# Diagonal score tiles of one causal attention sharing PSUM pairs: five turns of the ring per stage in place of eight

## The chip, the cores and the metric

The kernel runs on one core of one Trainium2 chip. The metric is the device time of one execution in microseconds (us): the median of three runs of the kernel before is 929.94 us (927.1 to 929.98). Beside it stands one execution taken by the hardware profiler, from which all rows below are read.

## The reference, cut to what matters

The program computes four layers in a row on a sequence of 2048 tokens with 256 features. The change touches only the first, a causal attention with 16 query heads and 4 key heads of 16 features each:

```python
q = q * cos + rotate_half(q) * sin          # (b, t, 16 heads, 16)
k = k * cos + rotate_half(k) * sin          # (b, t, 4 heads, 16)
attn = jnp.einsum('bikgd,bjkd->bkgij', qg, k) * scale
causal = jnp.tril(jnp.ones((t, t), dtype=bool))
attn = jnp.where(causal, attn, jnp.finfo(dt).min)
p = jax.nn.softmax(attn.astype(jnp.float32), axis=-1).astype(dt)
out = jnp.einsum('bkgij,bjkd->bikgd', p, v).reshape(b, t, H * D)
```

After it come a feed-forward layer with a Hadamard transform, a mixing along the features with decay matrices, and a layer of eight experts, each with its layer norm and its residual.

## The kernel before

**Stages.** Attention is done in 16 stages. Stage s takes the block of 512 queries `qb = s // 4` and the key head `g = s % 4` with its four query heads. Each stage computes the scores twice. First with queries along the partitions, to find each query's maximum (`max`); then, the maximum folded into the queries, with keys along the partitions, to exponentiate them (`exp`) into `pexp`, from which the product with the values (`pv`) is accumulated in the PSUM tensor `o_ps`.

**Tiles and the ring.** A tile covers one pair of heads `pr` (0 or 1), 128 rows and up to 512 columns for each of the two heads: up to 1024 float32 columns, one PSUM pair of two banks. A `max` tile is one query tile t of 128 and one key block c of 512; an `exp` tile is one key tile kt of 128 and the 512 queries. There are three such pairs, `pair0` to `pair2`, and every `max` and every `exp` takes the next one in turn (a turn of the ring). TensorE fills a pair, after the turn three places earlier has been read (`score_pair`, lines 862 to 871); VectorE then reads a `max` pair with one `tensor_reduce` (line 751), ScalarE an `exp` pair with one `activation` (line 830). On the diagonal a tile is narrower: 128, 256, 384 or 512 columns for each head, since what lies beyond the diagonal isn't computed, and four more matmuls of 128 columns add the triangle of the mask (lines 942 and 944, 960 and 962). So a stage has 8 * qb full tiles and 8 diagonal ones of each kind, and before the change each of these has a pair to itself: 320 `max` and 320 `exp` over all stages. The last stage does its two pairs of heads one after the other.

**What sets the order.** `attention_plan` (line 98) writes down one list of items, which all engines follow. For each `exp` of stage s it adds as many `max` of the next stages as keep pace (`issue_maxima`, line 113), `LEAD` = 4 tiles beyond the stage's own. When all `max` of a stage are issued, `max_end` (three short VectorE operations, lines 763 to 768) folds the maxima into the queries, and two exponentials later `qmT` transposes these queries. Side work stands at fixed indices of the stage's exponentials, through the helper `at` (line 135): `oT` (the output's transpose), `aT` and `y` (the output projection of a finished block), `xT`, `qkv` and `rope` (queries, keys and values of the next block; the four `rope` of block 1 run on VectorE, later ones on GpSimd), `qT` (queries of stage s + 2) and `kT`. All these pass through one PSUM bank, `misc`, one after the other, and most are copied out by ScalarE. `kT` transposes the keys of the next block into `kstack`, from which SyncE then issues four DMAs into `kz` (line 512); the first `max` of the next block's first stage waits for them (semaphore `kz_loaded`, line 932). For block 1 the two `kT` stand ahead of exp(2,0) and exp(2,1), for block 2 ahead of exp(6,6) and exp(6,8).

**Buffers.** An exponential is written into one of six `pexp` buffers, and waits until the `pv` of six exponentials earlier is done. A `pv` is planned one group of tiles late.

Of the kernel before, what the change touches and what calls it, by code (L numbers as in the profile page):

```python
# [30 lines left out]
P = 128  # L31
# [4 lines left out]
TB = 4  # L36
# [46 lines left out]
def max_tiles(s):  # L83

    qb = s // G
    tiles = [(t, pr, c, B if c < qb else (t + 1) * P)
             for t in range(TB) for pr in range(2) for c in range(qb + 1)]
    return tiles if heads_at_once(s) == R else sorted(tiles, key=lambda x: x[1])


def exp_tiles(s):

    qb, hs = s // G, heads_at_once(s)
    return [(kt, pr, max(kt - TB * qb, 0) * P)
            for h in range(R // hs) for kt in range(TB * qb + TB) for pr in range(h, h + hs // 2)]


def attention_plan():
# [31 lines left out]
    for s in range(NS):  # L130
        qb, g = divmod(s, G)
        n = len(exp_tiles(s))
        side = {}
# [8 lines left out]
        if s + 2 < NS:  # L142
            at(n // 2 - 2, ("qT", s + 2))
# [34 lines left out]
        for i in range(n):  # L178
# [13 lines left out]
            if (2 * i + 2) % heads_at_once(s) == 0:  # L192
                waiting.append(("pv", s, (2 * i + 2) // heads_at_once(s) - 1))
# [122 lines left out]
def sandwich_kernel(nc, a, out):  # L316
# [9 lines left out]
    pv_of = [pv_no[("pv", s, 2 * i // heads_at_once(s))] for s in range(NS) for i in range(len(exp_tiles(s)))]  # L326
# [12 lines left out]
    with ExitStack() as ctx:  # L339
# [395 lines left out]
        def vector_stage1(dve, link, items):  # L735
            for it in items:
# [10 lines left out]
                elif kind == "max":  # L747
                    s, i = it[1:]
                    t, pr, c, w = max_tiles(s)[i]
                    dve.wait_ge(S["max_full"], max_no[it] + 1)  # L750
                    nc.vector.tensor_reduce(pmax[s % 2][:, R * t + pr:R * t + pr + 3:2, c],  # L751
                                            pair[score_no[it] % 3][:, :, 0:w], AX.X, ALU.max
                                            ).then_inc(S["max_read"], 1)
# [38 lines left out]
        def scalar_stage1(act, items):  # L792
            cp = lambda o, i: nc.scalar.activation(o, i, ACT.Copy)
            for it in items:
# [28 lines left out]
                elif kind == "exp":  # L823
                    s, i = it[1:]
                    c0 = exp_tiles(s)[i][2]
# [4 lines left out]
                    nc.scalar.activation(pexp[n % PEXP][:, :, c0:B], pair[score_no[it] % 3][:, :, c0:B], ACT.Exp,  # L830
# [27 lines left out]
        def tensor_stage1(pe, items):  # L858
# [22 lines left out]
            for it in items:  # L881
# [41 lines left out]
                elif kind == "max":  # L923
                    s, i = it[1:]
                    qb, g = divmod(s, G)
                    t, pr, c, w = max_tiles(s)[i]
# [7 lines left out]
                    diag = c == qb  # L934
                    if it == ("max", 0, 0):
                        pe.wait_ge(S["ld_swap"], 96)
                    for j, rows in enumerate(row_halves):
                        m = mm(ps[:, j, 0:w], qt[s % 2][rows, P * t:P * (t + 1)], kz[rows, g, pr, B * c:B * c + w],  # L938
                               start=True, stop=not diag)
                    if diag:  # L940
                        for j, rows in enumerate(row_halves):
                            mm(ps[:, j, w - P:w], ident_b[rows, :], mask_q[rows, :], start=False, stop=False)
                        for j, rows in enumerate(row_halves):
                            m = mm(ps[:, j, w - P:w], swap_i[rows, :], swap_q[rows, :], start=False, stop=True)
                    m.then_inc(S["max_full"], 1)
                elif kind == "exp":
                    s, i = it[1:]
                    qb, g = divmod(s, G)
                    kt, pr, c0 = exp_tiles(s)[i]
                    half = pr if heads_at_once(s) < R else 0  # L950
                    if kt == 0 and pr == half:
                        pe.wait_ge(S["misc_drained"], misc_no[("qmT", s, half)] + 1)
                    ps = score_pair(it)
                    diag = kt >= TB * qb
                    for j, rows in enumerate(row_halves):
                        m = mm(ps[:, j, c0:B], kz[rows, g, pr, P * kt:P * (kt + 1)], qmt[(s + half) % 2][rows, c0:B],  # L956
                               start=True, stop=not diag)
                    if diag:
# [633 lines left out]
```

## Time and profile before

| | us |
|---|---|
| median of three runs | 929.94 (927.1 to 929.98) |
| the profiled execution | 926.36 |
| its span, first to last instruction | 924.5 |

| engine | busy us | share |
|---|---|---|
| TensorE (PE) | 754.1 | 82% |
| VectorE (DVE) | 625.2 | 68% |
| ScalarE (ACT) | 516.7 | 56% |
| GpSimd (POOL) | 399.2 | 43% |

The shares are averages over two halves with different limits: attention fills the first 480 us or so, the other layers the rest. They have to be read stretch by stretch. The span leaves 1.86 us of the profiled execution outside it.

### The profile page before, as it was taken

The page shows a single profiled execution, that of the slowest core. Times are in us where ns is not written, and L with a number is a line of the kernel's source. Part 1 is how long each engine was busy: PE and PEld are TensorE (multiplying, and loading weights), DVE is VectorE, ACT ScalarE, POOL GpSimd, SP SyncE. Part 2 cuts the span into 40 slices and gives each one's busy share as a digit, 9 for nine tenths or more (in the row PEclk, how much of TensorE's full clock was granted, in tenths as well). Part 3 has the DMA queues.
Part 4 walks back from the last instruction along what each step waited for, and adds up shares of the span by engine and source line. Part 5 has one row for each costly group of instructions (what it writes and reads, how often), then busy time and mean ns, then how long its engine had stood idle before and what let it go on. Part 6 is the DMA issues. An engine that isn't in the chain of part 4 may idle for free.

```text
span 924.5 us, 13795 instructions
## 1 busy us (share of the span) xinstructions
PE 754.1 (82%) x5252; PEld 473.9 (51%) x5252; DVE 625.2 (68%) x1150; ACT 516.7 (56%) x727; POOL 399.2 (43%) x445
## 2 busy tenths in 40 slices
PE   1577777677877677877788998899989999999994
PEld 0333333232322222222236876688778778778883
DVE  7788797989979989898606556667764574452211
ACT  1356587657877667777893644445534433443322
POOL 4103577108810313000003665467567666756763
PEclk9889799989979989899999998999999999999998
DMA  3001100100010000100000010031111011011000
GB/s 102 23 2 24 46 1 10 61 1 1 24 24 25 1 1 1 46 1 1 1 1 1 24 46 23 0 138 46 46 47 46 23 46 46 23 47 46 23 0 23
DMA packets 20785, 25.30 MB, mean 27 GB/s; under 512 B 3280, under 2 KB 19152, under 8 KB 19696
## 3 DMA queue, kind: packets, MB, share of 16 engines
q1 hardware_dynamic: 20720, 24.43, 8.4%
q8 instruction: 41, 0.67, 0.3%
q14 instruction: 24, 0.20, 0.1%
HBM read 20.17 MB, written 2.16 MB: 24 GB/s over the span
## 4 chain that ended last, share of the span: by engine, by line
PE 45%; DVE 33%; ACT 12%; issue 6%; POOL 3%; DMA 0%; ACTq 0%; POOLq 0%; DVEq 0%
DVE pmax L751 20%; ACT pexp L830 7%; PE pair L1453 5%; PE pair L1455 5%; PE pair L1454 5%; PE pair L1416 3%; PE pair L1418 3%; PE pair L1417 3%; PE pair L956 3%; PE pair L938 3%; PE pair L1447 2%; PE pair L1448 2%; PE tail L976 2%; PE tail L1486 1%; DVE dtmp L701 1%
## 5 line engine op out<-in xcount | busy, mean ns | idle before, releaser
L751 DVE TENSOR_REDUCE pmax<-pair 128x2 f32<-128x1024 f32 (+3 forms) x320 | 325.8, 1060 | 49.8 <-PE pair L938 31.6
L830 ACT ACTIVATE pexp<-pair 128x1024 bf16<-128x1024 f32 (+3 forms) x320 | 278.4, 897 | 94.3 <-PE pair L962 56.7
L1290 DVE TENSOR_TENSOR act<-act,pair 128x512 f32<-128x512 f32 x96 | 65.8, 686 | 186.4 <-ACT act L1203 186.2
L1134 POOL TENSOR_TENSOR hid<-act,hid 128x512 fp32r<-128x512 f32 x96 | 125.4, 1307 | 133.1 <-ACT hid L1175 133.1
L956 PE MATMUL pair<-qmt,kz 64*128 64x512 bf16 (+3 forms) x640 | 122.8, 381 | 48.9 <-DVE pmax L751 43.0
L938 PE MATMUL pair<-kz,qt 64*128 64x512 bf16 (+3 forms) x640 | 122.8, 381 | 46.8 <-ACT pexp L830 24.7
L1175 ACT ACTIVATE hid<-act 128x512 fp32r<-128x512 f32 x96 | 60.5, 630 | 142.9 <-POOL act L1163 120.5
L1163 POOL TENSOR_TENSOR act<-act,wb 128x512 f32<-128x512 f32 x64 | 88.4, 1381 | 46.7 <-DVE act L1290 46.7
L649 POOL TENSOR_TENSOR sdb<-veb,half 128x4 bf16<-128x4 bf16 x12 | 12.3, 1024 | 222.4 <-DVE veb L693 222.4
L1203 ACT ACTIVATE act<-pair 128x512 f32<-128x512 f32 x96 | 57.0, 593 | 69.6 <-PE pair L1455 39.8
L956 PEld LDWEIGHTS pair<-qmt,kz 64*128 64x128 bf16 x640 | 31.5, 95 | 124.9 <-DVE pmax L751 81.5
L938 PEld LDWEIGHTS pair<-kz,qt 64*128 64x128 bf16 x640 | 32.5, 97 | 95.5 <-ACT pexp L830 61.1
L976 PE MATMUL tail<-pexp,v 128*32 128x512 bf16 (+3 forms) x640 | 67.5, 375 | 5.3 <-ACT pexp L830 4.6
L1416 PE MATMUL pair<-hid,wd 128*128 128x512 f32 x128 | 50.7, 396 | 2.5 <-POOL hid L1134 2.5
L1447 PE MATMUL pair<-X,w 128*128 128x512 f32 x128 | 52.3, 408 | 0.0
L1448 PE MATMUL pair<-X,w 128*128 128x512 f32 x128 | 51.4, 401 | 0.0
L1453 PE MATMUL pair<-X,wgate 128*128 128x512 f32 x128 | 50.6, 396 | 0.0
L1418 PE MATMUL pair<-hid,wd 128*128 128x512 f32 x128 | 49.9, 390 | 0.0
L1454 PE MATMUL pair<-X,wgate 128*128 128x512 f32 x128 | 49.9, 390 | 0.0
L1455 PE MATMUL pair<-X,wgate 128*128 128x512 f32 x128 | 49.9, 390 | 0.0
L1455 PE MATMUL pair<-X,wup 128*128 128x512 f32 x128 | 49.9, 389 | 0.0
L1417 PE MATMUL pair<-hid,wd 128*128 128x512 f32 x128 | 49.8, 389 | 0.0
(203 smaller groups left out, 1408.0 us busy)
## 6 DMA issues: line engine op xcount, KB each, us to landing
wb<-router_rows SPq DMA_DIRECT2D x8, 1024.0 KB, 4.7
stage<-in_wg SPq DMA_DIRECT2D x8, 256.0 KB, 2.7
stage<-in_wu SPq DMA_DIRECT2D x8, 256.0 KB, 2.9
stage<-in_wd SPq DMA_DIRECT2D x8, 256.0 KB, 5.0
out_x<-x SPq DMA_DIRECT2D x4, 512.0 KB, 2.9
kz<-kstack SPq DMA_DIRECT2D x12, 128.0 KB, 2.4
x<-in_x SPq DMA_DIRECT2D x4, 256.0 KB, 3.4
stage<-in_w1t SPq DMA_DIRECT2D x2, 512.0 KB, 3.9
```

Source lines behind the costliest of these rows:

```text
L751: nc.vector.tensor_reduce(pmax[s % 2][:, R * t + pr:R * t + pr + 3:2, c], pair[score_no[it] % 3][:, :, 0:w], AX.X, ALU.max).then_inc(S["ma ...
L830: nc.scalar.activation(pexp[n % PEXP][:, :, c0:B], pair[score_no[it] % 3][:, :, c0:B], ACT.Exp, scale=DH ** -0.5).then_inc(S["exp_done"], 1)
L938: m = mm(ps[:, j, 0:w], qt[s % 2][rows, P * t:P * (t + 1)], kz[rows, g, pr, B * c:B * c + w], start=True, stop=not diag)
L956: m = mm(ps[:, j, c0:B], kz[rows, g, pr, P * kt:P * (kt + 1)], qmt[(s + half) % 2][rows, c0:B], start=True, stop=not diag)
L976: m = mm(o_ps[HP * r:HP * (r + 1), c0:B], v[:, kt, HP * g:HP * (g + 1)], pexp[(n + k) % PEXP][:, i, c0:B], start=(kt == 0), stop=(kt == TB ...
L1134: g.tensor_tensor(hid[n % 3][1][:], act_s[n % 3][:], hid[n % 3][0][:].bitcast(F32), ALU.subtract).then_inc(S["lo_done"], 1)
L1163: g.tensor_tensor(act_s[n % 3][:], act_s[n % 3][:], wb[e // 4][:, e % 4, :], ALU.mult).then_inc(S["scaled"], 1)
L1416: mm(acc[:, c, :], whi, hi[:], start=(u == 0), stop=False)
L1418: m = mm(acc[:, c, :], wlo, hi[:], start=False, stop=last)
L1453: mm(ps, whi, xhi, start=(c == 0), stop=False)
L1454: mm(ps, whi, xlo, start=False, stop=False)
L1455: m = mm(ps, wlo, xhi, start=False, stop=(c == KC - 1))
```

## The change

A diagonal tile may now consist of two pieces that lie side by side in one pair. Of the eight diagonal `max` tiles, the two of t = 3 (512 columns for each head) stay alone; for each pair of heads, t = 2 (384) and t = 0 (128) share one; the two of t = 1 (256 each) share one: five turns. The `exp` tiles do the same with kt. Full tiles now come first and diagonal ones last, in `max` as they did in `exp`. The number of matmuls and their widths stay the same. VectorE reads a pair of two pieces with two `tensor_reduce`, or with one where both pieces have the same t. ScalarE reads all 1024 columns with one `activation`. `pv` is grouped anew by `pv_groups`: in a stage of all heads the last two groups hold the four tiles of (k0+1, k0+3) and the one of k0+2. There are now 273 `max` and 273 `exp` in place of 320 each. Since a stage has 8 * qb + 5 exponentials and no longer 8 * qb + 8, side work whose index lies beyond the end is put at the last exponential (`min(i, n - 1)`), and `qT` follows the new middle.

```diff
 def max_tiles(s):
     qb = s // G
-    tiles = [(t, pr, c, B if c < qb else (t + 1) * P)
-             for t in range(TB) for pr in range(2) for c in range(qb + 1)]
-    return tiles if heads_at_once(s) == R else sorted(tiles, key=lambda x: x[1])
+    whole = heads_at_once(s) == R
+    tiles = []
+    for prs in ((0, 1),) if whole else ((0,), (1,)):
+        tiles += [[(t, pr, c, B, 0)] for t in range(TB) for pr in prs for c in range(qb)]
+        tiles += [[(TB - 1, pr, qb, B, 0)] for pr in prs]
+        tiles += [[(2, pr, qb, 3 * P, 0), (0, pr, qb, P, 3 * P)] for pr in prs]
+        tiles.append([(1, pr, qb, 2 * P, 2 * P * k) for k, pr in enumerate(prs)])
+    return tiles
...
+        tiles += [[(kt, pr, 0, 0)] for kt in range(k0 + 1) for pr in prs]
+        tiles += [[(k0 + 1, pr, P, 0), (k0 + 3, pr, 3 * P, 3 * P)] for pr in prs]
+        tiles.append([(k0 + 2, pr, 2 * P, 2 * P * k) for k, pr in enumerate(prs)])
...
+def pv_groups(s):
+    groups, have = [], []
+    pairs = heads_at_once(s) // 2
+    for i, tile in enumerate(exp_tiles(s)):
+        have.append(i)
+        if sum(len(exp_tiles(s)[k]) for k in have) == pairs * len({p[0] for k in have for p in exp_tiles(s)[k]}):
+            groups.append(have)
+            have = []
...
         def at(i, *items):
-            assert i < n
             for it in items:
-                side.setdefault(i, []).append(it)
+                side.setdefault(min(i, n - 1), []).append(it)
...
         if s + 2 < NS:
-            at(n // 2 - 2, ("qT", s + 2))
+            at(max(n // 2 - 2, 1), ("qT", s + 2))
...
+                    if len(pieces) == 2 and pieces[0][0] == pieces[1][0]:
+                        t, _, c, w, _ = pieces[0]
+                        ins = nc.vector.tensor_reduce(
+                            pmax[s % 2][:, R * t:R * t + R, c].rearrange("p (j k) -> p j k", j=2),
+                            ps[:, :, 0:2 * w].rearrange("p j (k n) -> p j k n", k=2), AX.X, ALU.max)
+                    else:
+                        for t, pr, c, w, at in pieces:
+                            ins = nc.vector.tensor_reduce(pmax[s % 2][:, R * t + pr:R * t + pr + 3:2, c],
+                                                          ps[:, :, at:at + w], AX.X, ALU.max)
...
-                    nc.scalar.activation(pexp[n % PEXP][:, :, c0:B], pair[score_no[it] % 3][:, :, c0:B], ACT.Exp,
+                    nc.scalar.activation(pexp[n % PEXP][:, :, 0:w], pair[score_no[it] % 3][:, :, 0:w], ACT.Exp,
```

TensorE in stage 6, the stage in which the keys of block 2 are brought in. Before, from the second `kT` (L909) on; L956, L960 and L962 fill an `exp` turn, L938, L942 and L944 a `max` turn, L976 is `pv`. The first `max` of stage 8, which waits for the keys, stands 26 rows behind the `kT`, after five `exp` turns:

```order
L909 MATMUL tail<-ident_b,ktok 128x128 x8
L956 MATMUL pair<-qmt,kz 128x512 x2
L960 MATMUL pair<-mask_k,ident_b 128x128 x2
L962 MATMUL pair<-swap_k,swap_i 128x128 x2
L938 MATMUL pair<-kz,qt 128x512 x2
L956 MATMUL pair<-qmt,kz 128x512 x2
L960 MATMUL pair<-mask_k,ident_b 128x128 x2
L962 MATMUL pair<-swap_k,swap_i 128x128 x2
```

The same place now (L953 is `kT`, L1001 to L1007 fill `exp`, L983 to L989 fill `max`):

```order
L953 MATMUL tail<-ident_b,ktok 128x128 x8
L1001 MATMUL pair<-qmt,kz 128x512 x2
L1005 MATMUL pair<-mask_k,ident_b 128x128 x2
L1007 MATMUL pair<-swap_k,swap_i 128x128 x2
L983 MATMUL pair<-kz,qt 128x256 x2
L987 MATMUL pair<-mask_q,ident_b 128x128 x2
L989 MATMUL pair<-swap_q,swap_i 128x128 x2
L983 MATMUL pair<-kz,qt 128x256 x2
L987 MATMUL pair<-mask_q,ident_b 128x128 x2
L989 MATMUL pair<-swap_q,swap_i 128x128 x2
L1001 MATMUL pair<-qmt,kz 128x512 x2
L1005 MATMUL pair<-mask_k,ident_b 128x128 x2
```

The first `max` of stage 8, which waits for the keys, follows two rows later: after two `exp` turns and one `max` turn in place of five and four. In stage 2, where block 1 is brought in, one `exp` turn lies between in place of four.

The same engine at the end of the exponentials of stage 6, before (one of the eight diagonal turns, the full `max` beside it, and the first row of the next diagonal turn):

```order
L956 MATMUL pair<-qmt,kz 128x384 x2
L960 MATMUL pair<-mask_k,ident_b 128x128 x2
L962 MATMUL pair<-swap_k,swap_i 128x128 x2
L938 MATMUL pair<-kz,qt 128x512 x2
L956 MATMUL pair<-qmt,kz 128x384 x2
```

and now, one turn of two pieces:

```order
L1001 MATMUL pair<-qmt,kz 128x384 x2
L1005 MATMUL pair<-mask_k,ident_b 128x128 x2
L1007 MATMUL pair<-swap_k,swap_i 128x128 x2
L1001 MATMUL pair<-qmt,kz 128x128 x2
L1005 MATMUL pair<-mask_k,ident_b 128x128 x2
L1007 MATMUL pair<-swap_k,swap_i 128x128 x2
L983 MATMUL pair<-kz,qt 128x512 x2
```

A turn is filled by twice as many matmuls, and no turn with few columns is left.

VectorE in stage 0 now (L591 to L605 is one `rope`, L795 a reduction). Before, at least one reduction stood between any two of the four `rope`; now the last three follow each other, and this is the last of them:

```order
L591 TENSOR_TENSOR qkv<-qkv,bqkv 128x384
L595 TENSOR_TENSOR rot<-qkv,cos 128x320
L596 TENSOR_TENSOR rot<-qkv,sin 128x20x8
L598 TENSOR_TENSOR rot<-qkv,sin 128x20x8
L600 TENSOR_TENSOR qtok<-rot 128x16x16
L604 TENSOR_TENSOR ktok<-rot 128x4x16 x4
L605 COPY v<-qkv 128x4x16
L795 TENSOR_REDUCE pmax<-pair 128x2 x2
L790 TENSOR_REDUCE pmax<-pair 128x4
```

The operations are the same as before; only their order against the reductions moved.

## Rows read from the trace of the kernel before

**Rows 1.** The page: TensorE and VectorE in 40 slices, tenths busy.
```profile
PE   1577777677877677877788998899989999999994
DVE  7788797989979989898606556667764574452211
```

**Rows 2.** Busy time by stretch: start:end length, busy us (instructions) of each engine, clock.
```profile
37.95:65.97 28.02, 19.11 (x224) 10.48 (x224) 20.81 (x65) 14.96 (x23) 0.00 (x0) 0.76 0.00 1
65.97:76.89 10.92, 8.72 (x136) 5.35 (x136) 7.53 (x13) 8.79 (x13) 0.00 (x0) 1.00 0.22 51
76.89:190.93 114.04, 81.78 (x910) 36.48 (x908) 99.98 (x144) 73.77 (x99) 60.43 (x109) 0.93 0.08 24
190.93:324.55 133.62, 101.74 (x942) 38.26 (x942) 119.29 (x137) 98.76 (x120) 48.47 (x66) 0.92 0.05 13
324.55:454.18 129.63, 99.24 (x868) 35.80 (x868) 114.18 (x146) 99.95 (x118) 11.86 (x13) 0.91 0.03 9
454.18:480.00 25.82, 20.09 (x150) 6.44 (x148) 1.36 (x7) 25.25 (x30) 0.00 (x0) 1.00 0.00 1
560.00:924.00 364.00, 336.75 (x1563) 273.86 (x1561) 183.06 (x403) 148.53 (x253) 222.61 (x201) 0.97 0.11 40
```

**Rows 3.** VectorE from 76.89 to 454.18 by groups: busy, mean ns, idle before.
```profile
L751 DVE TENSOR_REDUCE pmax<-pair 128x2 f32<-128x1024 f32 (+3 forms) x288 | 300.5, 1086 | 39.8 <-PE pair L938 31.6 <-PE pair L944 6.3
```

**Rows 4.** Reductions and full exponentials by form, over the span.
```profile
L751 DVE TENSOR_REDUCE pmax<-pair 128x2 f32<-128x1024 f32 x224 | 265.5, 1220 | 36.9 <-PE pair L938 31.6 <-PE pair L944 3.9
L751 DVE TENSOR_REDUCE pmax<-pair 128x2 f32<-128x768 f32 x32 | 30.4, 954 | 7.8 <-PE pair L944 7.6
L751 DVE TENSOR_REDUCE pmax<-pair 128x2 f32<-128x512 f32 x32 | 21.7, 686 | 5.0 <-PE pair L944 4.7
L751 DVE TENSOR_REDUCE pmax<-pair 128x2 f32<-128x256 f32 x32 | 13.1, 416 | 0.1
L830 ACT ACTIVATE pexp<-pair 128x1024 bf16<-128x1024 f32 x224 | 221.5, 1025 | 49.0 <-PE pair L956 34.4 <-PE pair L962 12.2
```

**Rows 5.** VectorE in order of time: start, length, what, idle before.
```profile
31.98 5.93 DVE L751 TENSOR_REDUCE pmax<-pair 128x2 f32<-128x256 f32 x8
...
128.05 1.99 DVE L751 TENSOR_REDUCE pmax<-pair 128x2 f32<-128x1024 f32 x2 [0.46 <-PE pair L938]
...
309.12 15.40 DVE L751 TENSOR_REDUCE pmax<-pair 128x2 f32<-128x1024 f32 x14 [0.23 <-PE pair L938]
```

**Rows 6.** Three of the stretches of single stages, columns as in rows 2.
```profile
98.52:123.19 24.67, 20.36 (x188) 9.03 (x188) 19.80 (x33) 17.58 (x24) 11.62 (x17) 0.77 0.13 43
224.89:253.90 29.01, 22.71 (x220) 8.31 (x220) 26.96 (x30) 22.93 (x27) 24.30 (x46) 0.94 0.07 19
324.55:366.30 41.75, 32.46 (x274) 11.74 (x274) 37.42 (x48) 32.20 (x37) 10.44 (x10) 0.88 0.00 1
```

**Rows 7.** TensorE at 63.55 to 64.26, columns as in rows 5: how a pair is filled.
```profile
63.55 0.34 PE L956 MATMUL pair<-qmt,kz 64*128 64x384 bf16 x2
...
63.84 0.38 PE L938 MATMUL pair<-kz,qt 64*128 64x512 bf16 x2
```

**Rows 8.** Stages 2 and 6 in order of time: second kT, DMAs, wait.
```profile
70.50 0.62 PE L909 MATMUL tail<-ident_b,ktok 128*128 128x128 bf16 x8 [0.41 <-ACT kstack L793]
...
76.77 0.39 PE L938 MATMUL pair<-kz,qt 64*128 64x512 bf16 x2 [0.53 <-DMA kz<-kstack]
...
157.86 0.62 PE L909 MATMUL tail<-ident_b,ktok 128*128 128x128 bf16 x8
...
159.56 2.54 SPq L512 DMA_DIRECT2D kz<-kstack  x4
164.02 0.39 PE L938 MATMUL pair<-kz,qt 64*128 64x512 bf16 x2 [0.16 <-DMA kz<-kstack]
```

**Rows 9.** TensorE after a long wait, columns as in rows 5.
```profile
95.15 0.39 PE L938 MATMUL pair<-kz,qt 64*128 64x512 bf16 x2 [2.31 <-DVE pmax L751]
96.28 0.61 PE L938 MATMUL pair<-kz,qt 64*128 64x512 bf16 x2 [0.74 <-DVE pmax L751]
```

More of the change, by code:

```diff
@@ L85, in max_tiles, with exp_width @@
     qb = s // G
-    tiles = [(t, pr, c, B if c < qb else (t + 1) * P)
-             for t in range(TB) for pr in range(2) for c in range(qb + 1)]
-    return tiles if heads_at_once(s) == R else sorted(tiles, key=lambda x: x[1])
-def exp_tiles(s):
-    qb, hs = s // G, heads_at_once(s)
-    return [(kt, pr, max(kt - TB * qb, 0) * P)
-            for h in range(R // hs) for kt in range(TB * qb + TB) for pr in range(h, h + hs // 2)]
+    whole = heads_at_once(s) == R
[6 more added lines that the diff above has]
+    return tiles
+def exp_tiles(s):
+    qb = s // G
+    k0 = TB * qb
+    whole = heads_at_once(s) == R
+    tiles = []
+    for prs in ((0, 1),) if whole else ((0,), (1,)):
+        tiles += [[(kt, pr, 0, 0)] for kt in range(k0 + 1) for pr in prs]
+        tiles += [[(k0 + 1, pr, P, 0), (k0 + 3, pr, 3 * P, 3 * P)] for pr in prs]
+        tiles.append([(k0 + 2, pr, 2 * P, 2 * P * k) for k, pr in enumerate(prs)])
+    return tiles
+def exp_width(tile):
+    return sum(B - c0 for _, _, c0, _ in tile)
+def pv_groups(s):
[6 more added lines that the diff above has]
+            have = []
+    assert not have
+    return groups
 def attention_plan():
@@ L191, in attention_plan @@
                 plan.append(later.pop(0)[1])
-            if (2 * i + 2) % heads_at_once(s) == 0:
-                waiting.append(("pv", s, (2 * i + 2) // heads_at_once(s) - 1))
+            ended = [j for j, group in enumerate(groups) if group[-1] == i]
+            if ended:
+                waiting.append(("pv", s, ended[0]))
                 if len(waiting) > 1:
@@ L925, in tensor_stage1 @@
                     qb, g = divmod(s, G)
-                    t, pr, c, w = max_tiles(s)[i]
                     if i == 0:
@@ L948, in tensor_stage1 @@
                     qb, g = divmod(s, G)
[L949 to L952, printed above, removed]
+                    half = exp_tiles(s)[i][0][1] if heads_at_once(s) < R else 0
+                    pe.wait_ge(S["misc_drained"], misc_no[("qmT", s, half)] + 1)
                     ps = score_pair(it)
[L954 to L958, printed above, removed]
[L959 to L962 removed]
+                    for kt, pr, c0, at in exp_tiles(s)[i]:
+                        diag = kt >= TB * qb
+                        edge = slice(at, at + P)
+                        for j, rows in enumerate(row_halves):
+                            m = mm(ps[:, j, at:at + B - c0], kz[rows, g, pr, P * kt:P * (kt + 1)],
+                                   qmt[(s + half) % 2][rows, c0:B], start=True, stop=not diag)
+                        if diag:
+                            for j, rows in enumerate(row_halves):
+                                mm(ps[:, j, edge], ident_b[rows, :], mask_k[rows, :], start=False, stop=False)
+                            for j, rows in enumerate(row_halves):
+                                m = mm(ps[:, j, edge], swap_i[rows, :], swap_k[rows, :], start=False, stop=True)
                     m.then_inc(S["exp_full"], 1)
```

46 lines of the change are left out of this document (22 added, 24 removed).

## The prediction, made before the changed kernel ran

> **What bounds the kernel now.** I read the slices first. VectorE stands at 7 to 9 tenths in the first 19 slices and TensorE at 7 or 8; from slice 24 on TensorE stands at 9 [rows 1]. The stretches say it in us: from 560 on TensorE is busy 336.75 of 364.00, and nothing of that half is changed. Of the 416.5 us from 37.95 to 454.18 VectorE is busy 20.80 + 7.54 + 99.98 + 119.29 + 114.18 = 361.8 [rows 2]. Only from 454.18 to 480 does ScalarE lead, with 25.25 of 25.82. So attention is a VectorE stream with 54.4 us of idle time: 10.6 in the first stages, then 14.1, 14.3 and 15.4 [rows 2]. Of what lies behind 76.89, 39.8 us stand in front of reductions, and TensorE's filling of a pair ended 37.9 of it [rows 3]. The gain can come from shorter VectorE work or from that idle time, and from nowhere else.
>
> **VectorE's own work.** Columns stay. A reduction costs 416, 686, 954 and 1220 ns for 256, 512, 768 and 1024 columns [rows 4]. In 15 stages two of 686 become one of 1220, 152 ns less each. But back to back they overlap: eight diagonal reductions, 6.55 us by those means, took 5.93, so 0.08 of each is hidden [rows 4, 5]. That leaves 0.07 us, times 15: **-1.1 us** (bounds -2.3 and 0). That a read of four dimensions keeps its rate is assumed. The Trainium skill ("VectorE: DVE Perf Modes", section "The TRN2 errata — SBUF-src ops pay a fixed extra latency per instruction") gives a PSUM reading of 120 cycles beside its elements at 0.96 GHz, so 15 x 125 ns = 1.9 us would be saved, an estimate from that page. The trace puts less at stake, as the eight in a row show, and the sum goes by the trace.
>
> **The idle time between 76.89 and 454.18.** When nothing disturbs, the ring feeds VectorE without gap: 14 reductions in 15.40 us [rows 5]. After each start of a stage it doesn't: 0.46 us idle, then two reductions, in 1.99 us [rows 5], and so on for ten turns. There the turns are paced by the exponentials beside them (1.02 us for a full one [rows 4] and more) and by copies of side work, and a short reduction (0.42 or 0.69) leaves VectorE with nothing to do for the rest of its turn. Before, the short ones of t = 0 and 1 stood in this stretch; now full ones do. In eight such turns the mean reduction was 0.885 us where qb = 1 and 1.02 where qb is 2 or 3, and is 1.22 now: 2.7 or 1.6 us more work done in the same time per stage [rows 4]. It can't exceed the stage's idle time: 4.87 of 24.67 in the stage from 98.52, 2.05 of 29.01 in that from 224.89, 4.33 of 41.75 in that from 324.55 [rows 6]. Taking the smaller of the gain and half of the idle time in quiet stages, I get 4.2 for three stages with qb = 1, 5.0 for four with qb = 2 and 5.5 for four with qb = 3: -14.7 us. Bounds: -43.8 (all idle time there) and 0.
>
> Against it stand the turns of two pieces, three `max` and three `exp` per stage. A piece of 384 columns with its mask is filled in 0.29 us at full clock (63.55 to 63.84 [rows 7]); a second piece, which has fewer columns, adds 0.24 by my estimate before the reader may begin. With three pairs in the ring a third of this shows: 0.08 x 6 x 11 stages = +5.3 (bounds 0, since VectorE may be covered by the turn before, and 15.8, all of it). In stage 4 `qkv` stands twice in a row and waits for a copy: +0.5. **Together -8.9 us.** ScalarE's saving (fewer activations) costs or brings nothing where VectorE leads.
>
> **The first stages, to 76.89.** Here 24 pairs of turns become 15, and 10.6 us are idle. Up to the end of stage 2's maxima, at 65.97, VectorE is busy 20.8 of 28.0 us [rows 2]; with 1.2 us in each reduction it waits less for fills, and three `rope` in a row keep it busy too. I take half of the 7.2 idle back: -3.8 with the merged reductions (bounds -7.2 and 0). Then comes the first cost. Stage 4's first `max` waits for the keys. Before, four turn pairs lay between the second `kT` and it, and yet it waited 0.53 us [rows 8]. Now one `exp` turn lies between. From the fill of the pair with `kT` to the keys' use it takes 76.77 - 70.50 = 6.3 us [rows 8], whatever else is done. But the maxima that used to fill this time aren't lost, they are done before: VectorE has nothing left of stage 3, and in front of the second `kT` stands `qT`, whose copy adds 0.6 and a place in ScalarE's queue. Counted from the end of stage 2's maxima I get 14.7 us to that `max` in place of 10.8: +3.9. **Together +0.1 us** (bounds -7.2, if the ring gains and the wait stays hidden, and +5, the whole 6.3 less one reduction).
>
> **Stage 6.** The same path: `kT` at 157.86, copied and its DMAs issued at 159.56, `max` at 164.02 after 0.16 of waiting: 6.2 us [rows 8]. Before, four full reductions of stage 7, 4.5 us, stood behind that `kT` and hid the path; now one, 1.2 us, is left. VectorE will stand idle some 3.3 us. In return it has done the others before `kT`, partly in time in which it now waits. I take 1.4 of the 3.3 us as won back so: **+1.9 us** (bounds 0 and +5). The Trainium skill ("DMA: Bandwidth & Descriptors", section "Anatomy of one DMA — SWDGE (gpsimd) path") puts one transfer at about 2.0 us fixed plus its bytes; from the first issue this would be an estimated 2.3 us where the trace has 4.46 to the landing of four. By the page the two stalls would be about 2 us shorter each; the trace decides.
>
> After a wait of 2.31 us TensorE's fills went from 0.39 to 0.61 us, its clock from 2.4 to 1.2 GHz [rows 9]. Both stalls are longer than that wait: **+1.0 us** for both, an estimate of four fills, 0.22 longer each (bounds 0 and 4).
>
> **Sum**: -1.1 - 8.9 + 0.1 + 1.9 + 1.0 = **-7.0 us**. The profiled execution would take 926.36 - 7.0 = 919.4. It lies 3.6 below the median of the runs, 929.94; against that median the change gives 922.9, and I forecast 923.
>
> **The rivals.**
>
> *The ring only trades (within 0.3%).* VectorE's gaps after a stage's start may come from the side work alone, whose copies occupy ScalarE and `misc` whatever the reduction's width; then half of the 14.7 is missing, and two-piece turns take their 5.3 and more. For it: the quiet stage from 224.89 has only 2.05 idle [rows 6]. Sum -7.0 + 7.3 = +0.3: 930. Against it: the 0.46 idle at 128.05 [rows 5] stands in a stretch without side work but the output's copy.
>
> *The keys' wait decides (slower).* Place: first `max` of stages 4 and 8. Each exposes the whole 6.2 less one reduction, 5.0, and TensorE then fills at half clock. If the maxima done earlier bring nothing, because the stretch before is paced by ScalarE, the two cost 10 + 2 in place of my net 3.9 + 1.9 + 1.0, so 5.2 more; with the 7.3 of the rival above missing too the sum is +5.5: 935. It decides once both stalls exceed 4 us and the later stages give back under 5.
>
> *Turns set the time (much faster).* If a turn of the ring costs the same whatever its width, 47 of 320 fewer pairs give more: in the first stages the whole 7.2 with no loss after it, and behind them the 14.7 without the price of two pieces. -1.1 - 7.2 - 14.7 + 0.5 + 1.9 + 1.0 = -19.6: 910.
>
> *The change doesn't do what it says*: it does; both kinds have 273 turns in the plan.
>
> **How the numbers follow.** Forecast 0.50 (its own range 919 to 927), ring only trades 0.20, keys' wait 0.15, turns set the time 0.15. This kernel's measurement tells 0.3%, 2.8 us, from no change: below 927.1 is faster, above 932.7 slower. Faster takes 0.48 of the forecast and 0.15 of the last, and 0.02 of the trade: 0.65; slower 0.15 and 0.01 of others: 0.16; same 0.19. A range that leaves out 2 in 10 goes from 914 to 933.
>
> **What would show each step.** VectorE's reductions: 305 in place of 320, some 2 us less busy, the 15 merged ones at 1.22 us. Its idle time in the ramps of stages 8 to 14 down by a third. TensorE at the first `max` of stages 4 and 8 waiting 3 us or more for the keys' DMA, and its clock at half behind. Stages 0 to 3 neither shorter nor longer. ScalarE's exponentials 273, and less busy without effect. I am wrong if reductions of two pieces are preceded by gaps over 0.3 us each, or if the second half, from `max_end` of the last stage on, differs by over 1 us.

## The result, and the profile after

The changed kernel takes **912.7 us** (median of four runs, 911.5 to 915.8) where the kernel before, run beside it, takes 929.55. The ratio is 0.983, 95% interval 0.980 to 0.986. The forecast was 923, and its range ended at 914: the sign was right, the size was not. The profiled execution takes 913.6 us with a span of 911.7, against 926.36 and 924.5 before, so the two profiles have 12.8 us to explain; the medians are 16.9 apart, since the profiled run of before was one of its faster ones.

The page after, TensorE and VectorE in 40 slices, answers [rows 1]:

```profile
PE   1576677687878778787888998799999999999993
DVE  7875979799989999998415764757755564452211
```

VectorE now has a hole in slice 4 (the 5 behind 787) and stands at 8 or 9 from slice 9 to 19, where before it changes between 7, 8 and 9. The stretches, columns as in [rows 2]: first stages, to the end of stage 8's maxima, to the end of the last maxima, the last exponentials, the second half.

```profile
38.11:71.62 33.51, 24.14 (x314) 14.75 (x314) 27.17 (x72) 18.40 (x24) 0.00 (x0) 0.75 0.00 1
71.62:194.49 122.87, 89.65 (x940) 40.14 (x940) 99.26 (x140) 75.86 (x88) 60.25 (x109) 0.83 0.09 27
194.49:443.39 248.90, 194.14 (x1832) 75.66 (x1832) 232.24 (x280) 199.25 (x219) 60.31 (x79) 0.96 0.04 12
443.39:467.25 23.86, 18.56 (x145) 6.12 (x144) 0.77 (x5) 23.14 (x27) 0.00 (x0) 1.00 0.00 1
548.00:911.70 363.70, 336.26 (x1558) 273.23 (x1558) 180.98 (x396) 147.16 (x250) 222.55 (x201) 0.97 0.12 40
```

Held against [rows 2] they part the program into three pieces that behave in three ways. The same boundaries in each trace (the starts of the `max_end` work of stages 0, 8 and 15, and the end of the span) give, in us:

| kernel | to the end of stage 8's maxima | stage 8 to the last maxima | from there to the end |
|---|---|---|---|
| before | 152.9 | 263.2 | 470.3 |
| changed | 156.4 | 248.9 | 468.3 |
| difference | +3.5 | -14.3 | -2.0 |

All of the gain lies behind stage 8. The idle time shows it. VectorE's reductions of before in the middle piece, busy and idle before:

```profile
L751 DVE TENSOR_REDUCE pmax<-pair 128x2 f32<-128x1024 f32 (+1 forms) x200 | 212.8, 1108 | 26.8 <-PE pair L938 22.2 <-PE pair L944 3.0
```

And those of the changed kernel there, by form:

```profile
L795 DVE TENSOR_REDUCE pmax<-pair 128x2 f32<-128x1024 f32 x158 | 184.7, 1219 | 11.8 <-PE pair L983 10.5
L795 DVE TENSOR_REDUCE pmax<-pair 128x2 f32<-128x768 f32 x14 | 13.4, 954 | 1.1 <-PE pair L989 0.9
L790 DVE TENSOR_REDUCE pmax<-pair 128x4 f32<-128x1024 f32 x6 | 7.4, 1226 | 0.0
L795 DVE TENSOR_REDUCE pmax<-pair 128x2 f32<-128x256 f32 x14 | 5.8, 416 | 0.0
```

26.8 us of idle time have become 11.8 + 1.1 = 12.9: 13.9 of the 14.3. VectorE waits only 1.1 us in all for the turns of two pieces (the last three rows).

The two stalls for keys, in order of time; first TensorE's rows, then VectorE's:

```profile
71.96 0.62 PE L953 MATMUL tail<-ident_b,ktok 128*128 128x128 bf16 x8 [1.01 <-ACT qt L837]
...
78.12 0.61 PE L983 MATMUL pair<-kz,qt 64*128 64x512 bf16 x2 [5.10 <-issue]
...
166.98 0.45 PE L983 MATMUL pair<-kz,qt 64*128 64x512 bf16 x2 [4.33 <-DMA kz<-kstack]
...
78.77 1.23 DVE L795 TENSOR_REDUCE pmax<-pair 128x2 f32<-128x1024 f32 x1 [6.46 <-PE pair L983]
...
167.46 1.23 DVE L795 TENSOR_REDUCE pmax<-pair 128x2 f32<-128x1024 f32 x1 [3.16 <-PE pair L983]
```

The first wait is put down to "issue", but what the line at 78.12 needs is the keys: the second `kT` of block 1 is filled at 71.96, 6.2 us earlier, the path that [rows 8] shows with 6.3. VectorE stands idle for 6.46 and 3.16 us and TensorE for 5.10 and 4.33; before, TensorE waited 0.53 and 0.16 us at these two places [rows 8].

### The profile page after: what moved, and what is told of

It reads as the page before. It is cut to its first block, busy times and chain, and to the rows that moved or that the text cites. A ratio compares the mean times of both kernels' runs of the same rounds, so it can differ in the third digit from the quotient of the medians.

```text
span 911.7 us, 13942 instructions
## 1 busy us (share of the span) xinstructions
PE 749.9 (82%) x5252; PEld 477.4 (52%) x5252; DVE 620.7 (68%) x1135; ACT 511.7 (56%) x680; POOL 399.1 (44%) x445
## 4 chain that ended last, share of the span: by engine, by line
PE 44%; DVE 33%; ACT 10%; issue 6%; POOL 4%; DMA 1%; SPq 0%; ACTq 0%; POOLq 0%; DVEq 0%
DVE pmax L795 18%; ACT pexp L874 5%; PE pair L1497 5%; PE pair L1498 4%; PE pair L1499 4%; PE pair L1460 3%; PE pair L983 3%; PE pair L1001 3%; PE pair L1462 3%; PE pair L1461 3%; PE pair L1491 2%; PE pair L1492 2%; PE tail L1020 2%; DVE pmax L790 1%; POOL act L1207 1%
## 5 line engine op out<-in xcount | busy, mean ns | idle before, releaser
L795 DVE TENSOR_REDUCE pmax<-pair 128x2 f32<-128x1024 f32 (+2 forms) x290 | 304.1, 1097 | 38.0 <-PE pair L983 26.3
L874 ACT ACTIVATE pexp<-pair 128x1024 bf16<-128x1024 f32 x273 | 272.8, 1022 | 76.4 <-PE pair L1007 42.1
L1178 POOL TENSOR_TENSOR hid<-act,hid 128x512 fp32r<-128x512 f32 x96 | 125.6, 1309 | 128.0 <-ACT hid L1219 128.0
L983 PE MATMUL pair<-kz,qt 64*128 64x512 bf16 (+3 forms) x640 | 122.2, 383 | 40.8 <-DVE pmax L795 14.0
L1001 PE MATMUL pair<-qmt,kz 64*128 64x512 bf16 (+3 forms) x640 | 119.2, 372 | 42.9 <-DVE pmax L795 34.2
L685 POOL TENSOR_TENSOR sdb<-veb,half 128x4 bf16<-128x4 bf16 x12 | 12.3, 1024 | 217.8 <-DVE veb L729 217.8
L1001 PEld LDWEIGHTS pair<-qmt,kz 64*128 64x128 bf16 x640 | 35.6, 95 | 108.4 <-issue 91.6
L983 PEld LDWEIGHTS pair<-kz,qt 64*128 64x128 bf16 x640 | 33.3, 98 | 88.8 <-ACT pexp L874 44.3
L1020 PE MATMUL tail<-pexp,v 128*32 128x512 bf16 (+3 forms) x640 | 65.2, 380 | 5.1 <-ACT pexp L874 4.5
## 6 DMA issues: line engine op xcount, KB each, us to landing
kz<-kstack SPq DMA_DIRECT2D x12, 128.0 KB, 2.4
```

The source lines that it names most:

```text
L795: ins = nc.vector.tensor_reduce(pmax[s % 2][:, R * t + pr:R * t + pr + 3:2, c], ps[:, :, at:at + w], AX.X, ALU.max)
L874: nc.scalar.activation(pexp[n % PEXP][:, :, 0:w], pair[score_no[it] % 3][:, :, 0:w], ACT.Exp, scale=DH ** -0.5).then_inc(S["exp_done"], 1)
L983: m = mm(ps[:, j, at:at + w], qt[s % 2][rows, P * t:P * (t + 1)], kz[rows, g, pr, B * c:B * c + w], start=True, stop=not diag)
L1001: m = mm(ps[:, j, at:at + B - c0], kz[rows, g, pr, P * kt:P * (kt + 1)], qmt[(s + half) % 2][rows, c0:B], start=True, stop=not diag)
L1020: m = mm(o_ps[HP * r:HP * (r + 1), c0:B], v[:, kt, HP * g:HP * (g + 1)], pexp[n % PEXP][:, i, at:at + B - c0], start=(kt == 0), stop=(kt = ...
L1178: g.tensor_tensor(hid[n % 3][1][:], act_s[n % 3][:], hid[n % 3][0][:].bitcast(F32), ALU.subtract).then_inc(S["lo_done"], 1)
```

## The experiments

Times are medians, with the ratio to the kernel before on the same chip and its 95% interval. The kernel before was at 927.9 us beside e1 to e4, 929.3 beside e5 to e7, 929.35 beside e8 to e11 and 928.85 beside e12 to e16. In all diffs `-` is the changed kernel unless said otherwise. The letters A and B mean in e1 to e3 other theories than in e8 to e11: there A has the gain in the maxima, here it says that both sides must be packed together.

### One side alone: e1, e2, e3

e1: nothing merged, but the diagonal maxima moved to the end of the stage. e2: maxima as changed, exponentials single. e3: the reverse, with the maxima single and in their old order.

```diff
 def max_tiles(s):                     # e1 (exp_tiles as in the kernel before)
-        tiles += [[(TB - 1, pr, qb, B, 0)] for pr in prs]
-        tiles += [[(2, pr, qb, 3 * P, 0), (0, pr, qb, P, 3 * P)] for pr in prs]
-        tiles.append([(1, pr, qb, 2 * P, 2 * P * k) for k, pr in enumerate(prs)])
+        tiles += [[(t, pr, qb, (t + 1) * P, 0)] for t in (3, 2, 0, 1) for pr in prs]
```

> The kernel before in every turn count (320 max, 320 exp, no two tiles share a pair); only the order of a stage's max tiles is the one of the changed kernel: full ones first, then t = 3, 2, 0, 1 of the diagonal. Theory A (width): the gain comes because the first turns of a stage, paced by side work and by full exponentials, now carry full reductions of 1.22 us in place of short ones; then this order alone gives most of what the change gave behind stage 7: 8 to 12 us faster than the kernel before. The keys' path isn't exposed, as four turns still stand between. Theory B (turns): a turn of the ring costs its hand-over whatever its width, and 47 fewer pairs of turns give the gain; then this kernel is as the kernel before, within 2 us.

> Only the max tiles share pairs (273 max, 320 exp in their old form). Theory A: nearly all of the change's gain, and less of its loss before stage 4 and 8, since in a stage 8 * qb + 8 exp turns remain and side work keeps its old places: 12 to 18 us faster than before. Theory B: half of it, 6 to 9 us.

> Only the exp tiles share pairs (320 max in their old order, 273 exp). Theory A: VectorE leads and its stream is as before, so 0 to 3 us faster, or slower by the exposed keys (stalls of some 3 us each before the first max of stages 4 and 8 if the plan leaves no turns between). Theory B: half of the gain, 6 to 9 us faster.

Measured: e1 924.4 us, 0.9957 [0.9939, 0.9975]; e2 926.1, 0.9988 [0.9969, 1.0006]; e3 921.4, 0.9927 [0.9906, 0.9949]. By the medians -3.5, -1.8 and -6.5 us, where e2's interval includes no change. The order alone does something, but less than A said and more than B; the maxima's merging alone does next to nothing, which neither theory said; the exponentials' merging alone does what B said. The two halves of the change, added, give less than half of the 16.9 us of the whole.

### Place of the diagonal maxima: e4

```diff
-        tiles += [[(t, pr, c, B, 0)] for t in range(TB) for pr in prs for c in range(qb)]
         tiles += [[(TB - 1, pr, qb, B, 0)] for pr in prs]
...
+        tiles += [[(t, pr, c, B, 0)] for t in range(TB) for pr in prs for c in range(qb)]
```

> The changed kernel with its five shared or full diagonal max tiles at the start of each stage and not at its end; the turn counts are the same. Theory A: all reductions are now of about the same length, so where the diagonal stands hardly matters: within 3 us of the changed kernel (913). The price of two pieces, which I put at 5 us, would show as more idle time if they stand where side work disturbs: up to 5 us slower than the changed kernel. Theory B: the same time as the changed kernel, within 2 us.

Measured: 913.6 us, 0.9837 [0.9806, 0.9869], the changed kernel's time. Where in a stage the merged turns stand doesn't matter for the whole. By pieces it moves a little: 160.0, 247.8 and 465.8 us, where the changed kernel has 156.4, 248.9 and 468.3.

### The waits for keys: e5, e6, e7, e13

```diff
-            if g == 2:
-                at(KEYS if qb else 0, ("kT", nb, 0))
-                at(KEYS + 2 if qb else 1, ("kT", nb, 1))
+            if g == (2 if qb else 1):                                  # e5
+                at((4 if qb == 1 else KEYS) if qb else 1, ("kT", nb, 0))
+                at((5 if qb == 1 else KEYS + 2) if qb else 2, ("kT", nb, 1))
```

The `kT` of block 1 goes from stage 2 into stage 1, that of block 2 from exponentials 6 and 8 to 4 and 5 of stage 6. e6 is the kernel before with its `kT` sent ahead too (those of block 1 by two exponentials, where e5 has four), e7 is e5 with each block's keys in separate transfers for the first two and last two heads, e13 moves block 1's alone.

> The changed kernel with the kT items earlier: block 1's ahead of exp(1,1) and exp(1,2) in place of exp(2,0) and exp(2,1), block 2's ahead of exp(6,4) and exp(6,5) in place of exp(6,6) and exp(6,8). VectorE's 6.46 us of idle time before the first max of stage 4 and the 3.16 before that of stage 8 should fall under 1 us each, and TensorE should keep its clock behind. If the stalls are paid in full, as VectorE leads there: 7 to 9 us faster than the changed kernel, near 905. If the time is merely lost elsewhere (ScalarE behind, copies in its queue): under 3 us.

> Control: the kernel before with its kT items earlier (block 1's ahead of exp(1,6) and exp(1,7), block 2's ahead of exp(6,4) and exp(6,5)). It waited for the keys 0.53 and 0.16 us only, so within 1.5 us of the kernel before. If it gains 5 us or more, the place of kT is worth something by itself, and what e5 shows isn't a price of the change.

> e5, and the keys of the first two heads of a block are sent as soon as their own kT is copied (eight DMAs of half the size in place of four, stages with g below 2 wait for the first four only). The path starts one kT earlier, some 3 us. If e5 still leaves a wait for keys before stage 4 or 8, this takes it away: up to 2 us faster than e5; if e5 leaves none, no difference.

> The changed kernel with the keys of block 1 alone sent earlier (ahead of the second and third exponentials of stage 1). By the stages of e5_keys_early, in which 10.9 us of the gain were there by the end of the maxima of stage 4 and 3.2 us more by that of stage 8: 901 to 903 us. If the two waits were worth the idle time of VectorE that stands at them (6.5 and 3.2 us): 905 to 907 us.

Measured: **e5 898.3 us**, 0.9675 [0.9647, 0.9703]; e6 929.9, 1.0017 [0.9998, 1.0035]; e7 900.1, 0.9686 [0.9658, 0.9714]; e13 905.85, 0.9756 [0.9732, 0.978]. e5 is the fastest kernel of this study, 14.4 us below the changed one, where 7 to 9 were expected. Earlier keys do nothing for the kernel before, and smaller transfers do nothing on top of e5. In e5 the first `max` of stage 4 no longer waits for keys, but 0.32 us for the copy of its queries:

```profile
69.10 0.39 PE L983 MATMUL pair<-kz,qt 64*128 64x512 bf16 x2 [0.32 <-ACT qt L837]
```

e13 puts 6.9 us to the first wait, as its smaller expectation had it, and leaves 7.5 to the second, though that left VectorE idle for only 3.2. (By stages the first is worth more: the maxima of stage 4 end at 89.4 us in e13 and at 100.0 in the changed kernel. Some of it is lost again up to the last maxima.)

The profiles of e5 and e13 say why the second costs so much more than its idle time. Both run stage 8 with the same instructions; e13 waits for block 2's keys, e5 doesn't. VectorE of e13 in order of time:

```profile
157.99 1.23 DVE L795 TENSOR_REDUCE pmax<-pair 128x2 f32<-128x1024 f32 x1 [3.32 <-PE pair L983]
159.93 1.23 DVE L795 TENSOR_REDUCE pmax<-pair 128x2 f32<-128x1024 f32 x1 [0.72 <-PE pair L983]
161.87 1.23 DVE L795 TENSOR_REDUCE pmax<-pair 128x2 f32<-128x1024 f32 x1 [0.71 <-PE pair L983]
163.81 5.75 DVE L795 TENSOR_REDUCE pmax<-pair 128x2 f32<-128x1024 f32 x5 [0.72 <-PE pair L983]
```

The same eight reductions in e5:

```profile
154.97 9.28 DVE L795 TENSOR_REDUCE pmax<-pair 128x2 f32<-128x1024 f32 x8
```

Stretches of 4 us of e13 (columns as in [rows 2]; the clock is the last but two):

```profile
158.00:162.00 4.00, 4.00 (x40) 1.88 (x36) 2.57 (x3) 2.12 (x3) 2.43 (x2) 0.50 0.49 197
162.00:166.00 4.00, 3.55 (x34) 1.28 (x30) 3.28 (x3) 2.90 (x4) 0.95 (x1) 0.80 0.01 4
166.00:170.00 4.00, 2.92 (x24) 1.13 (x24) 3.96 (x6) 3.14 (x4) 0.00 (x0) 1.00 0.01 4
170.00:174.00 4.00, 2.35 (x24) 0.78 (x22) 4.00 (x5) 2.39 (x4) 0.00 (x0) 0.98 0.00 0
174.00:178.00 4.00, 3.58 (x20) 0.70 (x18) 3.91 (x4) 1.88 (x3) 0.00 (x0) 0.50 0.00 0
```

Stage 8 between the ends of its maxima, first e13, then e5:

```profile
154.00:185.80 31.80, 23.43 (x218) 9.51 (x218) 25.63 (x28) 16.86 (x19) 3.39 (x2) 0.79 0.17 51
```

```profile
154.40:179.80 25.40, 18.17 (x218) 8.04 (x214) 25.20 (x29) 16.75 (x19) 3.39 (x2) 1.00 0.08 30
```

And of e5, its first two pieces and one such stretch of stage 8:

```profile
38.10:179.80 141.70, 104.24 (x1256) 51.24 (x1256) 126.19 (x213) 94.14 (x111) 60.17 (x109) 0.91 0.08 24
179.80:429.30 249.50, 195.36 (x1832) 76.70 (x1832) 232.58 (x280) 199.08 (x219) 60.23 (x79) 0.95 0.04 12
...
166.40:170.40 4.00, 1.99 (x16) 0.54 (x14) 4.00 (x4) 1.95 (x3) 0.00 (x0) 1.00 0.00 0
```

Behind the stall of 3.32 us TensorE works without a pause (4.00 of 4.00 us) at a clock of 0.50, 1.2 GHz, and feeds VectorE one reduction in 1.95 us, so that three more gaps of 0.7 follow. Eight reductions take 11.6 us (157.99 to 169.56) in place of 9.28. So 3.3 us of stall cost 3.3 + 2.3 = 5.6; over all of stage 8 it is 31.8 us (clock 0.79) against 25.4 (clock 1.00), 6.4 of the 7.5 us that the second wait costs.

The Trainium skill ("TensorE: Matmul & The Clock Gate", section "Part 1: The HAM clock gate (the "warmup" mystery)") has the lower clock as the default state, which activity ends; the rows from 158.00 to 170.00 agree. In the same section the Trainium skill puts the penalty of the ramp below 1% of a typical span. The two stalls cost 14.4 us, of which 6.46 + 3.16 = 9.6 are VectorE's idle time at them; what is left, 4.8 us or 0.5% of 912.7, agrees with that, whatever part of it is the clock's.

With the keys early the first piece shows its gain too: 141.7 us where before has 152.9 and the changed kernel 156.4. The middle piece is that of the changed kernel (249.5 and 248.9). With the keys' path out of the way the change itself is worth 929.9 - 898.3 = 31.6 us (e5 against e6), and the two waits take nearly half of that back. In the two profiles the three pieces bring 13.8, 13.4 and 4.8 us of it, so the first piece gains as much as the middle one.

### Number of turns, or what stands side by side: e8 to e11

All four have the keys early (block 1's `kT` one exponential later in e8 and e10 than in e5, block 2's in e8 and e11). e8 and e9 repeat e2 and e3. In e10 and e11 half of the stages are packed:

```diff
+def max_tiles(s):                     # e10 and e11: maxima packed in odd stages
+    if s % 2 == 1:
+        return max_packed(s)
+def exp_tiles(s):                     # e10: exponentials packed in even stages; e11: in odd ones
+    if s % 2 == 0:
+        return exp_packed(s)
```

> Packed maxima (273 turns) and single exponentials (320 turns) as in e2_max_packed, with the keys of blocks 1 and 2 sent earlier as in e5_keys_early. Theory A (a stage is only shortened where maxima and exponentials take turns one for one, and both lists are short): still about the time of before, 922 to 927 us. Theory C (each packed list is worth about half of the change, and in e2 the waits for keys hid it): half of the 31 us between e5 and e6, about 912 to 916 us.

> The mirror image: single maxima (320) and packed exponentials (273) as in e3_exp_packed, keys of blocks 1 and 2 sent earlier. Theory A (one for one): the gain of e3 and little more, 917 to 922 us. Theory C (each list half): 912 to 916 us.

> Maxima packed in the odd stages, exponentials in the even ones: the maxima of stage s+1 run beside the exponentials of stage s, so in each stretch both lists are packed (5 turns and 5) or both single (8 and 8). 297 turns of maxima and 296 of exponentials. Keys of blocks 1 and 2 sent earlier. Theory A (one for one): half of the 31 us between e6 and e5, 912 to 916 us. Theory B (each packed turn saves the same wherever it stands): the same 912 to 916 us; the two differ in e11.

> Both lists packed in the odd stages and single in the even ones: almost as many packed turns as in e10, but beside packed exponentials always stand single maxima, and the other way round. Keys of blocks 1 and 2 sent earlier. Theory A (one for one): no more than the mean of e8 and e9, 920 to 926 us. Theory B (additive): as e10, 912 to 916 us.

Measured: e8 927.7 us, 0.9999 [0.9978, 1.002]; e9 920.2, 0.9905 [0.9868, 0.9942]; e10 919.1, 0.9896 [0.9866, 0.9927]; e11 926.0, 0.9972 [0.9948, 0.9996]. Theory C (each half its half, hidden by the waits in e2 and e3) falls with e8. e10 and e11 have the same number of merged turns within one, and their intervals don't touch: the additive theory falls, A holds in its order, though e10 gives 10 us where A said 15. VectorE's reductions in the middle piece of e8, e9, e10 and e11, a row of each kernel:

```profile
L786 DVE TENSOR_REDUCE pmax<-pair 128x2 f32<-128x1024 f32 (+3 forms) x188 | 205.2, 1135 | 24.5 <-PE pair L974 17.0 <-PE pair L980 6.0
```

```profile
L786 DVE TENSOR_REDUCE pmax<-pair 128x2 f32<-128x1024 f32 (+1 forms) x200 | 212.4, 1108 | 23.5 <-PE pair L974 20.5 <-PE pair L980 1.5
```

```profile
L812 DVE TENSOR_REDUCE pmax<-pair 128x2 f32<-128x1024 f32 (+2 forms) x194 | 208.6, 1121 | 20.6 <-PE pair L1000 17.0 <-PE pair L1006 2.3
```

```profile
L812 DVE TENSOR_REDUCE pmax<-pair 128x2 f32<-128x1024 f32 (+2 forms) x194 | 209.1, 1122 | 26.6 <-PE pair L1000 20.2 <-PE pair L1006 5.0
```

Idle time 24.5, 23.5, 20.6 and 26.6 us, where before has 26.8 and the changed kernel 12.9. Aligned in half of the stages (e10) the idle time is near the mean of those two, 19.9; crossed (e11), the packed turns bring the middle piece nothing. The reading: the ring is filled in one fixed order for two readers. With 5 turns against 8, two of one kind stand in a row three times a stage. With three pairs, the `max` behind two exponentials takes the pair of the `max` just before it, so TensorE can fill it only when VectorE has read that one, and VectorE waits for the fill. Such a place in e8, TensorE's two exponentials in a row (x4) and the `max` behind them, then VectorE:

```profile
240.90 0.86 PE L992 MATMUL pair<-qmt,kz 64*128 64x512 bf16 x4
241.94 0.39 PE L974 MATMUL pair<-kz,qt 64*128 64x512 bf16 x2 [0.18 <-DVE pmax L786]
...
242.38 1.23 DVE L786 TENSOR_REDUCE pmax<-pair 128x2 f32<-128x1024 f32 x1 [0.49 <-PE pair L974]
```

From 195 to 405 us of e8 VectorE waits so behind two exponentials in a row 11 times, 5.7 us in all; the kernel before has no such wait there. In e9 it is the maxima that stand in a row, which lets ScalarE wait, and ScalarE doesn't lead; that may be why e9 keeps 9 us and e8 none, but no run separates it.

### Equal widths without merging: e12

```diff
 def max_tiles(s):                     # all single, 8 turns; exponentials single too
+    tiles = [diag(t, pr) for t in (1, 0) for pr in range(2)]
+    tiles += [[(t, pr, c, B, 0)] for t in range(TB) for pr in range(2) for c in range(qb)]
+    return tiles + [diag(t, pr) for t in (3, 2) for pr in range(2)]
```

> Nothing is merged: 320 turns of maxima and 320 of exponentials. Only the order of the maxima differs: the diagonal tiles of 256 and 128 columns stand first in a stage and those of 512 and 384 last, so that (the maxima running four turns ahead) within a block each maximum stands beside an exponential of its own width. Keys of blocks 1 and 2 sent earlier. Theory W (the price of a turn is that of the slower of its two sides, so only unequal widths side by side cost): most of the gain of both lists packed, 900 to 912 us. Theory N (the number of turns counts, a fixed price for each): no more than e1_max_last gave, 922 to 927 us.

Measured: 923.7 us, 0.9939 [0.9921, 0.9958], 5.2 us below before: by the whole time theory N is right. By the pieces it is less plain. VectorE's reductions in the middle piece of e12:

```profile
L780 DVE TENSOR_REDUCE pmax<-pair 128x2 f32<-128x1024 f32 (+1 forms) x200 | 212.7, 1108 | 18.6 <-PE pair L968 14.9 <-PE pair L974 1.4
```

There 8.2 of the 13.9 us of idle time are gone without one turn fewer, and the piece takes 254.0 us in place of 263.2 (e6, the kernel before with its keys early, has 26.7 and 262.9). So short maxima beside full exponentials account for more than half of the idle time that the change removed. The rest, down to the 248.9 us of the changed kernel, needs the merging. In the first piece e12 gains nothing (156.6 us, before 152.9 and e6 155.5), where e5 has 141.7: what is won there needs the merging too, though the clock differs as well (0.84 in e12, 0.91 in e5).

### Block 0 alone, and a shorter lead: e16, e14

e16 packs both lists in stages 0 to 3 only (`if s < G` in place of the parity above); e14 is e5 with `LEAD = 3` for `LEAD = 4`.

> Both lists packed in stages 0 to 3 alone (5 turns in place of 8), single from stage 4 on; keys of blocks 1 and 2 sent earlier. By the stages of e5 and e6, in which the maxima of stage 4 end 10.9 us earlier with both lists packed: 917 to 921 us. If the first stages give only what the prediction gave them (3.8 us): 925 to 927 us.

> e5_keys_early with the maxima three turns ahead of the exponentials in place of four: since a stage has three turns fewer, four turns are a larger part of it. If the lead only has to cover the way from the last maximum to the first exponential, 896 to 900 us; if three are too few for it, each stage pays a turn of about 1.1 us, 905 to 915 us.

Measured: e16 925.7 us, 0.9979 [0.9948, 1.001], not told from no change. The higher expectation, 917 to 921, failed at both of its steps. From 38.1 to the end of stage 4's maxima at 94.2 it took 56.1 us against 61.8 in e6, so 5.7 us were won there and not 10.9. And from there to the end of stage 8's maxima it lost more than that, 101.1 us at a clock of 0.80 where e6, with the same lists of tiles there, took 93.7 at 0.90. Their rows, first e16, then e6:

```profile
94.20:195.30 101.10, 77.69 (x750) 33.37 (x750) 83.71 (x112) 65.70 (x84) 49.67 (x76) 0.80 0.09 27
```

```profile
100.00:193.70 93.70, 70.77 (x752) 30.20 (x752) 81.50 (x103) 65.49 (x86) 46.51 (x70) 0.90 0.10 29
```

Why the clock was lower is open. e14 901.4 us, 0.9709 [0.9673, 0.9745]: three turns of lead nearly suffice, and four are better by about 3 us.

## Why the prediction missed, step by step

The two terms of the sum that failed most are the price of turns of two pieces (+5.3, measured near 0) and the idle time won (-14.7 in all, of which some 9.2 behind stage 8, measured -13.9 there, the price included). Under the second lies the step that failed most clearly: the exponentials' merging was put at nothing. The cost of the keys' wait was mis-sized as well, the other way. The difference of the two profiled traces at the prediction's own places, in us:

| step | forecast | measured |
|---|---|---|
| to the end of stage 2's maxima | -3.8 | -6.1 |
| from there to the first `max` of stage 4 | +3.9 | +7.5 |
| stages 4 to 7 | about -2 | -2.3 |
| first `max` of stage 8 | +1.9 | +3.9 |
| rest of stage 8, at low clock | about -0.3 | +0.6 |
| end of stage 8's maxima to the last | about -6.4 | -14.3 |
| last maxima to the end | 0 | -2.0 |

(Where the prediction has one number for several stages it is split by their count. Behind the end of stage 8's maxima lie those of stages 9 to 15, seven of its eleven: three of the four stages of 5.0 and the 5.5 give -9.2 of idle time won, and with seven elevenths of the price of 5.3 and half of the -1.1 this is -6.4. Stage 8 has a quarter of the 5.0, its part of the price and half of the clock's 1.0. -2 is -4.2 and what is left of the price, of `qkv` and of the clock.)

- **The price of turns of two pieces, +5.3, was wrong.** I charged a third of each second piece's fill. Behind stage 8 VectorE waits 1.1 us for the 14 turns of 768 and 256 columns, and not at all for the merged 1024; the kernel before waited 1.2 us for its 14 of 768 there. The bound of 0 in the text, VectorE covered by the turn before, is what happened. Only in the first stages, up to 78.1 us, do such turns stand on the mean behind gaps over the 0.3 us that I named as a sign of error (six turns, 2.9 us), and before the six of 768 columns had 4.3 there.
- **The idle time won, some -9.2 behind stage 8, was too small, -13.9 measured.** The mechanism was there: a short reduction wastes the rest of its turn. But I counted it by VectorE's mean reduction and cut it to half of the idle time in quiet stages. (The -14.7 doesn't follow from the rows that the prediction shows either: by the three stages of [rows 6] its rule gives 7.3 + 4.1 + 6.4 = 17.8. And the stretch that it calls 416.5 us long is 416.2.) e12 shows that it is a matter of both readers, and e8, e9 and e11 that neither side's merging does it alone. The prediction treated the exponentials' merging as without effect ("costs or brings nothing where VectorE leads"), and that is the step that failed: with the keys early the maxima's merging alone brings nothing (e8, 927.7 us), and the exponentials' on top of it 29.4 us (e5, 898.3).
- **The first stages.** Both terms were too small and nearly cancelled again: -6.1 + 7.5 = +1.4, forecast +0.1. The path from `kT` to keys was right, 6.2 us. What failed is where it starts: the forecast of 14.7 us from the end of stage 2's maxima leaves 14.7 - 6.3 = 8.4 to the second `kT`, and it took 71.96 - 59.84 = 12.1. The `kT` stood at 71.96, even later than before (70.50), though those maxima ended 6.1 us earlier; so maxima that end earlier only lengthen the wait.
- **The stall of stage 6**: idle 3.16 us, forecast 3.3, but I took 1.4 back that wasn't won. The estimate of 2.3 us that the prediction takes from the Trainium skill was set against the wrong thing. It is for one transfer, from a section on those that GpSimd issues, and the page of the kernel before has nearly the same for one of these, issued by SyncE: `kz<-kstack SPq DMA_DIRECT2D x12, 128.0 KB, 2.4`, where the last number is the median us from issue to landing. The 4.46 us are for four: SyncE takes 2.54 us to issue them [rows 8], and the keys are used 1.9 us behind that.
- **The clock, +1.0.** Four fills at 0.22 us longer each was too little: behind the stall of stage 8 alone e13 loses 2.3 us at 1.2 GHz. By e13 and e5 the two waits cost 14.4 us in all, where the prediction has 3.9 + 1.9 + 1.0 = 6.8.
- **The last exponentials.** One of the named signs of error came: from the last `max_end` on, 2.0 us less. It stands two exponentials later in the program (behind the fifth of stage 15's 30, before behind the third of 32), and ScalarE, which leads there, has 23.14 us left in place of 25.25 [rows 2]. What follows the last exponentials is unchanged within 0.5 us.

VectorE's own work went as forecast in its operations (305 reductions in the program, the merged ones at 1221 ns), but it is busy 620.7 us in place of 625.2, 4.5 less where I had said some 2. Of the rivals, "turns set the time" (910 us) came nearest by its number and by its rows behind stage 8. But its premise, that a turn costs the same whatever its width, doesn't fit e12, and its first stages "with no loss after it" did not happen, so part of its nearness is luck. "The keys' wait decides" was right on both stalls being exposed (TensorE waits 5.10 and 4.33 us); the later stages gave back 14 us, not under 5.

## What to carry to other kernels

When two engines read one ring of buffers in a fixed alternation, a short tile of one beside a full tile of the other leaves the first one idle: merge or match the short tiles of both sides together, and expect little from one side (here none or 9 us, of 31.6 for both). Unequal counts put two tiles of one kind in a row, and the other reader then waits for its own pair to be filled. When a stretch gets shorter, look for the transfer that it had covered and move its issue by as much; the idle time in the profile is only part of what such a wait costs, as the clock behind it may fall.

## What was not expected of the hardware

That TensorE's clock makes a short wait dear: 3.3 us of idle time and 2.3 more behind it. And in e13 it fell to half once more in the same stage, from 174.00 on, when in the 4.00 us ahead VectorE had been busy for all 4.00 and TensorE for 2.35. In e5 TensorE worked only 1.99 of 4.00 us in a like stretch, and the clock stayed at 1.00. So these rows don't tell what makes it fall. The early pieces of e6, e12 and e16 have clocks of 0.87, 0.84 and 0.83, and a part of their differences may be of this kind; that stays open.
